# Layer norms moved from ScalarE to VectorE, with one power on GpSimd, and new orders, in an attention and expert layer

### What is the reference?

```python
c_kv = x @ W_kv_down
k_rope = rotary(c_kv @ W_k_rope); q_rope = rotary(x @ W_q_rope)
scores = (einsum(q, k) + einsum(q_rope, k_rope)[:, None]) / sqrt(HD + D_R)
w = softmax(where(causal, -inf, scores))
x = layernorm(x + (w @ v) @ W_o)                     # (x - m) / sqrt(v + eps)
probs = softmax(x @ Wg); topv, topi = top_k(probs, 2)
moe = sum_e cw[:, e] * (gelu(x @ Wu[e]) @ Wd[e]);  shared = gelu(x @ W1) @ W2
x = layernorm(x + shared + moe)
```

### What was edited?

The norm is (x - m) * (v + eps)^(-1/2). Before, GpSimd adds the epsilon, raises to the power and makes the shift -m * rstd, one per tile, and ScalarE applies scale and shift. After, VectorE adds the epsilon at the end of variance1 and variance2, GpSimd does the power alone, and VectorE applies the norm with one tensor_scalar per tile, subtract and then multiply. The five orders are new from start to end; of them only some lines at the start of TensorE's and at the end of three are shown. Over the 36 hidden splits (split_hidden), VectorE has 15 and GpSimd 21; before they had 17 and 19.

```diff
 PE_ORDER = """
-    down_project:2:0@4 project_rope:1:0@3 project_v:1:0@0 project_qk:1:0@6 project_qk:2:0@2 down_project:3:0@5
-    project_rope:2:0@1 keep_warm:0:1 project_v:2:0@4 project_rope:3:0@3 project_v:3:0@0 max_group:0:0@1
...
-    down:2:5@5 up:3:5@6 down:2:6@4 down:2:7@0 up:3:6@1 up:3:7@2 down:2:8@5 up:3:8@3 down:3:0@6 down:3:1@4
-    down:3:2@1 down:3:3@0 down:3:4@5 down:3:5@2 down:3:6@3 down:3:7@6 down:3:8@4
+    down_project:2:0@4 project_qk:1:0@3 keep_warm:0:1 project_rope:1:0@0 project_qk:2:0@6 project_v:1:0@2
+    project_v:2:0@5 project_rope:2:0@1 down_project:3:0@4 max_group:0:0@0 max_group:0:1@3 max_group:0:2@6
+    max_group:0:3@1 project_qk:3:0@4 max_group:0:4@0 max_group:0:5@3 max_group:0:6@6 project_rope:3:0@1
...
+    up:3:6@6 down:2:7@1 down:2:8@3 up:3:7@5 down:3:0@0 down:3:1@4 down:3:2@1 up:3:8@2 down:3:3@3 down:3:4@6
+    down:3:5@0 down:3:6@5 down:3:7@4 down:3:8@1
 """
...
 DVE_ORDER = """
-    add_expert:2:2 add_expert:2:3 add_expert:2:4 split_hidden:3:2 add_expert:2:5 split_hidden:3:3
-    split_hidden:3:4 add_expert:2:6 add_expert:2:7 add_expert:2:8 moments2:2:0 split_hidden:3:7 add_expert:3:0
-    add_expert:3:1 add_expert:3:2 add_expert:3:3 variance2:2:0 add_expert:3:4 add_expert:3:5 add_expert:3:6
-    add_expert:3:7 add_expert:3:8 moments2:3:0 variance2:3:0 moments2:3:1 variance2:3:1
+    add_expert:2:6 split_hidden:3:2 split_hidden:3:3 add_expert:2:7 add_expert:2:8 moments2:2:0 add_expert:3:0
+    variance2:2:0 add_expert:3:1 split_hidden:3:7 add_expert:3:2 norm2:2:0 add_expert:3:3 add_expert:3:4
+    add_expert:3:5 add_expert:3:6 add_expert:3:7 add_expert:3:8 moments2:3:0 variance2:3:0 moments2:3:1
+    variance2:3:1 norm2:3:0 norm2:3:1
 """
...
 POOL_ORDER = """
-    split_hidden:2:6 split_hidden:2:7 deviation2:1:0 split_hidden:3:1 split_hidden:3:0 split_hidden:2:8
-    split_hidden:3:5 split_hidden:3:6 split_hidden:3:8 deviation2:2:0 deviation2:3:0 deviation2:3:1
...
+    split_hidden:2:8 gate_experts:3:0 split_hidden:3:4 split_hidden:3:5 split_hidden:3:6 deviation2:2:0
+    split_hidden:3:8 deviation2:3:0 deviation2:3:1
...
-        N_ROUND, N_V, N_NORM, N_ROUTE, N_GATE, N_RSTD = 3, 3, 5, 2 + 2 * NT, 3, 2
-        N_LN1, N_LN2, N_SUM = 1 + 2 * NT, 2 * NT, 1 + NE * NT
+        N_ROUND, N_V, N_NORM, N_ROUTE, N_GATE = 3, 3, 5, 2 + 2 * NT, 3
+        N_LN1, N_SUM = 2 + 2 * NT, 1 + NE * NT
...
+        def tiles_of(n, j):
+
+            return slice(j * NT // LAST_PARTS[n], (j + 1) * NT // LAST_PARTS[n])
+
+        def ln2_before(n, j):
+
+            parts = sum(LAST_PARTS[:n]) + j
+            return 2 * (n * NT + tiles_of(n, j).start) + parts
...
-                sp.wait_ge(act_norm2, n * NT + (j + 1) * NT // LAST_PARTS[n])
+                sp.wait_ge(dve_norm2, n * NT + tiles_of(n, j).stop)
...
-                pe.wait_ge(act_norm1, (n + 1) * NT)
+                pe.wait_ge(dve_norm1, (n + 1) * NT)
...
-            def norm1(n, j):
-                act.wait_ge(pool_shift1, (n + 1) * NT)
-                for t in range(NT):
-                    act.activation(tokens[:, n, t, :], tokens[:, n, t, :], ACT.Identity, bias=shift[0][:, n, t:t + 1],
-                                   scale=rstd[0][:, n, t:t + 1]).then_inc(act_norm1, 1)
-
-            def norm2(n, j):
-                tiles = range(j * NT // LAST_PARTS[n], (j + 1) * NT // LAST_PARTS[n])
-                act.wait_ge(pool_shift2, n * NT + tiles.stop)
-                for t in tiles:
-                    act.activation(tokens[:, n, t, :], tokens[:, n, t, :], ACT.Identity, bias=shift[1][:, n, t:t + 1],
-                                   scale=rstd[1][:, n, t:t + 1]).then_inc(act_norm2, 1)
-
...
             def deviation1(n, j):
                 pool.wait_ge(dve_ln1, (n + 1) * N_LN1)
-                pool.tensor_scalar(var_eps[0][:, n, :], mean_var[0][:, n, :, 1], EPS, None, ALU.add
-                                   ).then_inc(pool_rstd1, 1)
-                pool.wait_ge(pool_rstd1, N_RSTD * n + 1)
                 pool.tensor_tensor(rstd[0][:, n, :], var_eps[0][:, n, :], minus_half[:, :], ALU.pow
                                    ).then_inc(pool_rstd1, 1)
-                pool.wait_ge(pool_rstd1, N_RSTD * n + 2)
-                for t in range(NT):
-                    pool.tensor_scalar(shift[0][:, n, t:t + 1], mean_var[0][:, n, t, 0:1], rstd[0][:, n, t:t + 1], -1.0,
-                                       ALU.mult, ALU.mult).then_inc(pool_shift1, 1)
 
             def deviation2(n, j):
-                tiles = slice(j * NT // LAST_PARTS[n], (j + 1) * NT // LAST_PARTS[n])
-                done = N_RSTD * (sum(LAST_PARTS[:n]) + j)
-                pool.wait_ge(dve_ln2, n * N_LN2 + (j + 1) * N_LN2 // LAST_PARTS[n])
-                pool.tensor_scalar(var_eps[1][:, n, tiles], mean_var[1][:, n, tiles, 1], EPS, None, ALU.add
-                                   ).then_inc(pool_rstd2, 1)
-                pool.wait_ge(pool_rstd2, done + 1)
+                tiles = tiles_of(n, j)
+                pool.wait_ge(dve_ln2, ln2_before(n, j) + 2 * (tiles.stop - tiles.start) + 1)
                 pool.tensor_tensor(rstd[1][:, n, tiles], var_eps[1][:, n, tiles], minus_half[:, tiles], ALU.pow
                                    ).then_inc(pool_rstd2, 1)
-                pool.wait_ge(pool_rstd2, done + 2)
-                for t in range(tiles.start, tiles.stop):
-                    pool.tensor_scalar(shift[1][:, n, t:t + 1], mean_var[1][:, n, t, 0:1], rstd[1][:, n, t:t + 1], -1.0,
-                                       ALU.mult, ALU.mult).then_inc(pool_shift2, 1)
 
...
                 for t in range(NT):
                     dve.wait_ge(dve_ln1, n * N_LN1 + 2 + t)
                     dve.bn_aggr(mean_var[0][:, n, t, :], stats[0][:, n, t, :]).then_inc(dve_ln1, 1)
+                dve.wait_ge(dve_ln1, (n + 1) * N_LN1 - 1)
+                dve.tensor_scalar(var_eps[0][:, n, :], mean_var[0][:, n, :, 1], EPS, None, ALU.add).then_inc(dve_ln1, 1)
+
+            def norm1(n, j):
+                dve.wait_ge(pool_rstd1, n + 1)
+                for t in range(NT):
+                    dve.tensor_scalar(tokens[:, n, t, :], tokens[:, n, t, :], mean_var[0][:, n, t, 0:1],
+                                      rstd[0][:, n, t:t + 1], ALU.subtract, ALU.mult).then_inc(dve_norm1, 1)
 
...
             def variance2(n, j):
-                for i, t in enumerate(token_tiles(n, j)):
-                    dve.wait_ge(dve_ln2, n * N_LN2 + j * N_LN2 // LAST_PARTS[n] + 1 + i)
+                tiles = tiles_of(n, j)
+                count = tiles.stop - tiles.start
+                for i, t in enumerate(range(tiles.start, tiles.stop)):
+                    dve.wait_ge(dve_ln2, ln2_before(n, j) + 1 + i)
                     dve.bn_aggr(mean_var[1][:, n, t, :], stats[1][:, n, t, :]).then_inc(dve_ln2, 1)
+                dve.wait_ge(dve_ln2, ln2_before(n, j) + 2 * count)
+                dve.tensor_scalar(var_eps[1][:, n, tiles], mean_var[1][:, n, tiles, 1], EPS, None, ALU.add
+                                  ).then_inc(dve_ln2, 1)
+
+            def norm2(n, j):
+                tiles = tiles_of(n, j)
+                dve.wait_ge(pool_rstd2, sum(LAST_PARTS[:n]) + j + 1)
+                for t in range(tiles.start, tiles.stop):
+                    dve.tensor_scalar(tokens[:, n, t, :], tokens[:, n, t, :], mean_var[1][:, n, t, 0:1],
+                                      rstd[1][:, n, t:t + 1], ALU.subtract, ALU.mult).then_inc(dve_norm2, 1)
 
```

More of the change, by code:

```diff
@@ L128 @@
-    down:3:2@1 down:3:3@0 down:3:4@5 down:3:5@2 down:3:6@3 down:3:7@6 down:3:8@4
+    down_project:2:0@4 project_qk:1:0@3 keep_warm:0:1 project_rope:1:0@0 project_qk:2:0@6 project_v:1:0@2
+    project_v:2:0@5 project_rope:2:0@1 down_project:3:0@4 max_group:0:0@0 max_group:0:1@3 max_group:0:2@6
+    max_group:0:3@1 project_qk:3:0@4 max_group:0:4@0 max_group:0:5@3 max_group:0:6@6 project_rope:3:0@1
+    max_group:0:7@0 transpose_max:0:0@3 max_group:0:8@5 max_group:0:9@6 max_group:0:10@2 max_group:0:11@0
@@ new lines @@
+    score_group:0:0@3 project_v:3:0@5 score_group:0:1@6 score_group:0:2@2 score_group:0:3@0 score_group:0:4@3
+    transpose_max:0:1@6 score_group:0:5@4 max_group:1:0@2 values_step:0:0 values_step:0:1 values_step:0:2
+    max_group:1:1@0 max_group:1:2@3 max_group:1:3@2 max_group:1:4@4 values_step:0:3 score_group:0:6@6
+    score_group:0:7@0 max_group:1:5@3 max_group:1:6@2 max_group:1:7@4 max_group:1:8@6 max_group:1:9@1
+    max_group:1:10@0 max_group:1:11@3 max_group:2:0@2 max_group:2:1@4 values_step:0:4 max_group:2:2@6
@@ new lines @@
+    score_group:0:8@1 score_group:0:9@0 transpose_max:1:0@3 score_group:0:10@2 score_group:0:11@4
+    max_group:2:3@1 max_group:2:4@6 max_group:2:5@3 max_group:2:6@0 max_group:2:7@2 max_group:2:8@4
+    max_group:2:9@1 max_group:2:10@6 values_step:0:5 values_step:0:6 values_step:0:7 score_group:1:0@3
+    score_group:1:1@0 max_group:2:11@2 max_group:3:0@4 max_group:3:1@5 score_group:1:2@1 score_group:1:3@3
```

(103 more changed lines are left out.)

31 lines of the change are left out of this document (19 added, 12 removed).

### What did one profiled run look like?

One profiled execution on the slowest core, in us unless ns is written; L12 is line 12 of the kernel. 1 busy time (PEld: TensorE's weight loads), 2 busy tenths in 40 slices (PEclk: granted clock), 3 DMA queues, 4 the chain that ended last, 5 costly groups with the idle time before them and its releaser, 6 DMA issues.

```text
span 134.9 us, 4012 instructions; the slowest of 8 cores (132.0 to 134.9 us)
## 1 busy us (share of the span) xinstructions
PE 119.2 (88%) x1512; PEld 94.0 (70%) x1512; DVE 100.5 (75%) x276; ACT 104.7 (78%) x209; POOL 90.9 (67%) x161
## 2 busy tenths in 40 slices
...
GB/s 124 175 52 86 181 203 197 206 177 223 150 196 196 103 149 7 5 0 10 0 0 5 0 7 0 5 2 0 5 0 0 44 0 0 44 0 5 0 41 39
...
## 3 DMA queue, kind: packets, MB, share of 16 engines
...
## 4 chain that ended last, share of the span: by engine, by line
PE 59%; DVE 18%; DMA 13%; issue 3%; ACT 3%; POOL 1%; SPq 1%; POOLq 0%; DVEq 0%
PE banks L621 35%; DMA stacks<-stacks 10%; PE banks L723 8%; PE avbank L744 8%; DVE neg_max L1069 4%; DMA xT_in<-x_turned 3%; DVE xT_in L1161 3%; DVE rope_products L1063 2%; DVE rope_rows L443 2%; DVE qk L1033 2%; DVE stacks L504 1%; PE banks L690 1%; PE banks L726 1%; PE banks L753 1%; DVE rope_rows L445 1%
## 5 line engine op out<-in xcount | busy, mean ns | idle before, releaser
L1069 DVE TENSOR_REDUCE neg_max<-banks 128x2 f32<-128x512 f32 (+1 forms) x48 | 29.7, 680 | 1.7 <-PE banks L690 1.6
L879 ACT ACTIVATE probs<-banks 128x512 f32<-128x512 f32 x48 | 26.2, 660 | 5.3 <-PE banks L723 2.5
L450 POOL TENSOR_TENSOR hid_lo<-wide_in,hid_hi 128x512 f16<-128x512 f32 x19 | 22.4, 1196 | 8.5 <-ACT wide_in L926 8.5
L979 POOL TENSOR_SCALAR_AFFINE_SELECT probs<-probs 128x256 f32<-128x256 f32 (+1 forms) x48 | 22.1, 482 | 6.5 <-ACT probs L879 5.7
L925 ACT ACTIVATE hid_hi<-banks 128x512 f16<-128x512 f32 x36 | 24.2, 673 | 2.4 <-PE banks L621 2.3
L621 PE MATMUL banks<-wide_hi,hid_hi 128*128 128x128 f16 x144 | 25.0, 219 | 0.0
L621 PE MATMUL banks<-wide_lo,hid_hi 128*128 128x128 f16 x144 | 25.0, 219 | 0.0
L621 PE MATMUL banks<-wide_hi,hid_lo 128*128 128x128 f16 x144 | 25.0, 219 | 0.0
L926 ACT ACTIVATE wide_in<-banks 128x512 f32<-128x512 f32 x36 | 24.6, 683 | 0.0
L1161 DVE SCALAR_TENSOR_TENSOR xT_in<-banks,gates,xT_in 128x128 f32<-128x128 f32 x64 | 19.5, 344 | 3.4 <-PE banks L621 1.3
L621 PE MATMUL banks<-x1T_lo,wide_hi 128*128 128x256 f16 x72 | 19.6, 273 | 0.0
...
## 6 DMA issues: line engine op xcount, KB each, us to landing
...
```

The source lines that it names most:

```text
L450: engine.tensor_tensor(hid[LO][:, e, :], hid_full[:, e, :], hid[HI][:, e, :], ALU.subtract).then_inc(semaphores["split_hidden"], 1)
L879: act.activation(probs[:, g, :], bank_of["score_group", n, g], ACT.Exp, scale=SCORE_SCALE).then_inc(act_exp, 1)
L979: pool.affine_select(out=block_of, in_=block_of, compare_op=ALU.is_ge, fill=0.0, base=0, pattern=[[0, heads], [1, P]], channel_multiplier= ...
L1069: dve.tensor_reduce(maxima(n)[:, t, piece, first:first + nh], bank_of["max_group", n, g].rearrange("p (h k) -> p h k", h=nh), AX_X, ALU.ma ...
```

### How fast was the old version?

| what | before |
|---|---|
| median of 3 runs | 135.96 us |
| the profiled execution's own time | 136.8 us |
| its span, slowest core (all cores) | 134.9 us (132.0 to 134.9) |
| TensorE busy, matmuls | 119.2 us (88%) |
| VectorE busy | 100.5 us (75%) |
| ScalarE busy | 104.7 us (78%) |
| GpSimd busy | 90.9 us (67%) |
| chain that ended last | TensorE 59%, VectorE 18%, DMA 13% |

### Did it help?

Run time went up by 5.9%.

The changed kernel took 144.26 us (median of 4 runs, 143.34 to 144.65) where the kernel before took 135.94 us: a ratio of 1.059, with a 95% interval of 1.0536 to 1.0645. It is 8 us slower.

What follows compares the result with a forecast made beforehand. TensorE was taken to set the time once attention has started, with the norm on the path only at the end. 136.0 less 1.5 us there, the orders put at nothing, gave 134.4 us, range 132.3 to 136.8.

Steps and rivals of the forecast that it cites:

- the price and the place of the norms on VectorE: Sixteen norms moved to VectorE, about 0.2 us each, were claimed off the path except for the norm at the end.
- the nine "tiny" epsilons: Epsilon additions moved from GpSimd to VectorE: nine tiny operations, some 0.1 us for the one at the end.
- That TensorE sets the pace: Once attention has started: TensorE busy all 10.00 us from 90 to 100 us, VectorE 0.84 us free; norm changes don't shorten its queue.
- The gain at the end: Last statistics to end of last norm, 3.62 us before: 1.34 + 0.28 - 0.1, about 1.5 us saved.
- The new orders: Filling TensorE's idle 2.08 us from 22 to 35 us could give up to 2 us; new start waits could cancel it; nothing.
- The strongest way to the other side: VectorE stops for GpSimd's powers, eight times about 0.7 us, half reaching TensorE (2.8 us); rearranged start 2 more: 139.2 us.

### Why was the prediction wrong?

The forecast was 134.4 us, with a range of 132.3 to 136.8; the kernel took 144.26 us.

**The main cause.** The norms and epsilons, plain tensor_scalar operations on VectorE, waited for whatever GpSimd was doing. The changed kernel took 144.26 us. The same kernel took 137.41 us with these operations in another form of tensor_scalar, which also writes a sum and did not wait, and with the mean not subtracted; the kernel before took some 136 us. So about 6.9 of the 8 us are this wait. With the norms put in the orders of before, both forms ran on one chip and differed by the same 6.9 us: 143.26 against 136.41. In the changed kernel a norm took 0.33 to 0.35 us with GpSimd idle and up to 1.2 us beside one of its hidden splits; in the other form none took over 0.348 us. The missing subtraction is not the reason: with it left out but the plain form kept, the time stayed at 143.82 us.

**The step that failed** is the price and the place of the norms on VectorE: about 0.2 us each, "off the path". They took 0.69 us on average, 11.0 us per core for sixteen, where sixteen times 0.21 make 3.4; the nine "tiny" epsilons took 3.1 us on the slowest core. The price was read from the statistics over the same tile, an operation of another kind, and nothing was asked of what GpSimd does meanwhile. About 5.7 of the 11.0 us are waiting (11.04 less sixteen times 0.334), and some 1.6 of the epsilons' 3.1 (nine at their shortest times, 0.15 to 0.17, would take 1.5). That is 7.3 us of waiting on VectorE, and 6.9 us came back when it was gone: it was nearly all on the path.

**That TensorE sets the pace**, so that work on VectorE is free, was taken from a row that showed VectorE with 0.84 us of 10 free. The changed kernel has 13.8 us more busy time on VectorE, and VectorE's share of the chain went from 18% to 40%. TensorE, which was busy throughout in both stretches before, idled 2.17 us between 80 and 90 us, at a granted clock of 0.86, and 1.53 us between 110 and 120 us.

**The gain at the end** was forecast as 1.5 us and measured as 1.39 us: 3.62 us before, 2.23 after. The last norm on VectorE took 0.35 us, not 0.21, and the epsilon ahead of it 0.16, not 0.1. The gain did not shorten the kernel even without the wait. With the form that does not wait, in the orders of before, the end was just as short, and the kernel took 136.41 us, no different from before. The stretch ahead of it, from the last exponential of the scores to the first statistics of the last batch's second norm, took 54.6 us on every core, where the kernel before took 53.1 to 53.3: 1.4 us, the whole gain. VectorE's extra work is the likely taker; that was not isolated.

**The new orders** were put at nothing. With the form that does not wait they took 137.41 us against 136.41 us for the old ones, about 1 us worse. They took 53.1 us for the stretch just named, 1.5 less than the old orders with the same norms, but its start, the end of the last exponential, came at 76.7 us in place of 74.0 (medians of the cores). By then 13 more matmuls are done in the new order, some 0.9 us at the 140 in 10 us of the kernel before (an estimate); the rest is time lost ahead of the experts, and its cause was not looked for further. With the norms back on ScalarE and GpSimd, the new orders took 142.98 us: they do not suit the old norms, at least not with the norms at the places chosen there.

**The strongest way to the other side** was given as 139.2 us, by VectorE stopping for each power on GpSimd and by a worse start. VectorE did idle for the powers, for 3.0 us in all. That was not the main cost: with the form that does not wait it idled for them too, 4.1 us, and the kernel took 137.41 us. The dear thing was not waiting for GpSimd's results, but waiting while GpSimd did something unrelated.
